# Second mixture of experts: up weights copied to fixed addresses, inner rows produced already turned

## The diff under test

Two pairs of SBUF tiles, `up_hi` and `up_lo`, hold one tile's up weights at fixed addresses. VectorE copies the high part (1024 elements a partition) and the first half of the low part (512), GpSimd the second half of the low part (512). The weights are then the stationary operand of the up products and the tile's rows the moving one, so that the inner rows come out turned, and the four transposes and their PSUM tiles go. GELU, the high part and the low part follow from SBUF. The first copies wait until all rows are scattered, since the new tiles lie where those rows lay; the row buffer is a tile of the stage before, and a part of it is zeroed by GpSimd there.

```diff
         @block.gpsimd
+            def copy_up(i):
+                if i >= ROUTED:
+                    return
+                wait(pool, up_ready, i - 1)
+                pool.tensor_copy(up_lo[i % 2][:, 512:W1], w_lo[:, bass.ds(of(i), 1), 512:W1].bitcast(F32)).then_inc(half_copied, 1)
+
             pool.wait_ge(words_ready, 2)
+            of = experts(nc, rt, mybir.EngineType.Pool)
+            pool.wait_ge(w_lo_ready, E)
+            pool.wait_ge(scattered, 16 * NT * TOP)
+            copy_up(0)
+            copy_up(1)
+            copy_up(2)
             for i in range(ROUTED):
...
                 pool.indirect_dma_start(target, bass.IndirectOffsetOnAxis(ap=rows[k][:, ID:ROW].bitcast(I32), axis=0),
                                         y[k], None, compute_op=ALU.add).then_inc(added[i % 2], 16)
+                copy_up(i + 3)
...
         @block.scalar
-                wait(act, h_turned, i - 1)
+                wait(act, h_lo_ready, i - 1)
                 act.activation(h[i % 2][:], u_ps[i % 2][:], ACT.Gelu_apprx_tanh).then_inc(h_ready, 1)
...
-                act.wait_ge(h_turned, i + 1)
+                act.wait_ge(h_ready, i + 1)
                 wait(act, down_ready, i - 1)
-                act.activation(h_hi[i % 2][:], h_ps[i % 2][:], ACT.Copy).then_inc(h_hi_ready, 1)
+                act.activation(h_hi[i % 2][:], h[i % 2][:], ACT.Copy).then_inc(h_hi_ready, 1)
...
         @block.vector
+            def copy_up(i):
+                if i >= ROUTED:
+                    return
+                wait(dve, up_ready, i - 1)
+                dve.tensor_copy(up_hi[i % 2], w_hi[:, bass.ds(of(i), 1), 0:W1].bitcast(F32))
+                dve.tensor_copy(up_lo[i % 2][:, 0:512], w_lo[:, bass.ds(of(i), 1), 0:512].bitcast(F32)).then_inc(copied, 1)
...
+            dve.wait_ge(scattered, 16 * NT * TOP)
+            copy_up(0)
             low(0)
+            copy_up(1)
             low(1)
+            copy_up(2)
             low(2)
             hidden_low(0)
             for i in range(ROUTED):
                 low(i + 3)
                 hidden_low(i + 1)
+                copy_up(i + 3)
                 wait(dve, added[i % 2], 16 * ((i - BUFS) // 2 + 1))
                 dve.wait_ge(down_ready, i + 1)
                 dve.tensor_scalar(y[i % BUFS], o_ps[i % 2][:, 0:D], rows[i % BUFS][:, bass.ds(of(i) + D, 1)], None, ALU.mult).then_inc(scaled, 1)
...
         @block.tensor
                 pe.wait_ge(x_lo_ready, i + 1)
+                pe.wait_ge(copied, i + 1)
+                pe.wait_ge(half_copied, i + 1)
                 wait(pe, h_ready, i - 1)
-                for c in range(DC):
-                    cols = slice(F2 * c, F2 * c + F2)
-                    high, low = (w[:, bass.ds(of(i), 1), cols] for w in (w_hi, w_lo))
-                    pe.matmul(u_ps[i % 2][:], x_hi[i % 2][:, c, :], high, start=(c == 0), stop=False)
-                    pe.matmul(u_ps[i % 2][:], x_hi[i % 2][:, c, :], low, start=False, stop=False)
-                    last = pe.matmul(u_ps[i % 2][:], x_lo[i % 2][:, c, :], high, start=False, stop=(c == DC - 1))
+                for f in range(FC):
+                    for c in range(DC):
+                        cols = slice(F2 * c + P * f, F2 * c + P * f + P)
+                        to = u_ps[i % 2][:, f, :]
+                        pe.matmul(to, up_hi[i % 2][:, cols], x_hi[i % 2][:, c, :], start=(c == 0 and f == 0), stop=False, skip_group_check=True)
+                        pe.matmul(to, up_hi[i % 2][:, cols], x_lo[i % 2][:, c, :], start=False, stop=False, skip_group_check=True)
+                        last = pe.matmul(to, up_lo[i % 2][:, cols], x_hi[i % 2][:, c, :], start=False, stop=(c == DC - 1), skip_group_check=True)
                 last.then_inc(up_ready, 1)
...
             for i in range(ROUTED):
                 turn_rows(i + 3)
                 up(i + 2)
-                turn_hidden(i + 1)
                 down(i)
```

More of the change, by code:

```diff
@@ L113, in place_tiles @@
         self.padding = sbuf(st, "rt_padding", [P, ROW])
-        self.all_rows = sbuf(st, "rt_rows", [P, NT, ROW])
-        self.rows = self.all_rows[:, 0:PAIR, :]
-        self.group_rows = [self.rows[:, GROUP * r:GROUP * (r + 1), :] for r in range(2)]
         self.rank = sbuf(st, "rt_rank", [P, PAIR, E])
@@ L136, in place_tiles, with hold_rows @@
         self.clear_at = sbuf(st, "rt_clear_at", [1, ROUTED], I32)
+    def hold_rows(self, sbuf, st, name):
+        self.all_rows = sbuf(st, name, [P, NT, ROW])
     def load(self, sp, aps, loaded):
@@ L908, in pair_attention_stage @@
     with ExitStack() as st:
+        rt.hold_rows(sbuf, st, "pa_rows")
         late = {e: [w2_hi[:, e, GROUP * D * r:GROUP * D * (r + 1)].bitcast(F32) for r in range(2)] for e in (4, 6, 7)}
@@ L938, in pair_attention_stage @@
                  "kv_ready q_ready kv_read q_read first_ready scores_ready exp_ready attn_ready proj_ready ha_ready summed logits_ready "
-                 "logits_read gate_exp_ready chosen_ready counted placed table_step table_ready slabs_ready stored padded w_hi_ready").split()
+                 "logits_read gate_exp_ready chosen_ready counted placed table_step table_ready slabs_ready stored padded w_hi_ready rows_zeroed").split()
         (first_added, second_added, step, first_turned, attn_turned, second_turned, lT_ready, attnT_ready, l2T_ready,
          kv_ready, q_ready, kv_read, q_read, first_ready, scores_ready, exp_ready, attn_ready, proj_ready, ha_ready, summed, logits_ready,
-         logits_read, gate_exp_ready, chosen_ready, counted, placed, table_step, table_ready, slabs_ready, stored, padded, w_hi_ready) = (
+         logits_read, gate_exp_ready, chosen_ready, counted, placed, table_step, table_ready, slabs_ready, stored, padded, w_hi_ready, rows_zeroed) = (
              sem("pa_" + n) for n in names)
@@ L1012, in scatter @@
             def scatter(g):
+                pool.wait_ge(rows_zeroed, 1)
                 pool.wait_ge(placed, g + 1)
@@ L1019, in _ @@
             power(0, 0)
+            pool.memset(rt.all_rows[:, :, DEST:ID], 0.0).then_inc(rows_zeroed, 1)
             power(0, 1)
@@ L1720, in second_mixture_stage @@
 def second_mixture_stage(nc, block, sbuf, psum, sem, keep, ln, routing, routed_rows, target):
-    ident, w_hi, w_lo, rows, rows_in, y, words_ready, w_lo_ready = keep
+    ident, w_hi, w_lo, rows, rows_in, y, words_ready, w_lo_ready, scattered = keep
     ln_w, ln_b, w_qkv = ln
@@ L1734, in second_mixture_stage @@
         h_lo = [sbuf(st, f"m2_h_lo{i}", [P, FC, P], F32R) for i in range(2)]
+        up_hi, up_lo = ([sbuf(st, f"m2_{n}{i}", [P, W1], F32R)[:] for i in range(2)] for n in ("up_hi", "up_lo"))
         x_ps = [psum(st, f"m2_x_ps{i}", [P, CW])[:, 0:D].rearrange("p (c n) -> p c n", c=DC) for i in range(2)]
         u_ps = [psum(st, f"m2_u_ps{i}", [P, FC, P]) for i in range(2)]
-        h_ps = [psum(st, f"m2_h_ps{i}", [P, FC, P]) for i in range(2)]
         o_ps = [psum(st, f"m2_o_ps{i}", [P, CW]) for i in range(2)]
         marks = sem("m2_marks")
-        x_turned, x_ready, x_hi_ready, x_lo_ready, up_ready, h_ready, h_turned, h_hi_ready, h_lo_ready, down_ready, scaled = (
-            sem("m2_" + n) for n in ("x_turned", "x_ready", "x_hi_ready", "x_lo_ready", "up_ready", "h_ready", "h_turned", "h_hi_ready",
+        x_turned, x_ready, x_hi_ready, x_lo_ready, up_ready, h_ready, copied, h_hi_ready, h_lo_ready, down_ready, scaled = (
+            sem("m2_" + n) for n in ("x_turned", "x_ready", "x_hi_ready", "x_lo_ready", "up_ready", "h_ready", "copied", "h_hi_ready",
                                      "h_lo_ready", "down_ready", "scaled"))
+        half_copied = sem("m2_half_copied")
         added = [sem(f"m2_added{i}") for i in range(2)]
@@ L1827, in hidden_low @@
                 dve.wait_ge(h_hi_ready, i + 1)
-                dve.tensor_tensor(h_lo[i % 2][:], h_ps[i % 2][:], h_hi[i % 2][:].bitcast(F32), ALU.subtract).then_inc(h_lo_ready, 1)
+                dve.tensor_tensor(h_lo[i % 2][:], h[i % 2][:], h_hi[i % 2][:].bitcast(F32), ALU.subtract).then_inc(h_lo_ready, 1)
             dve.wait_ge(words_ready, 2)
             of = experts(nc, rt, mybir.EngineType.DVE)
+            dve.wait_ge(w_lo_ready, E)
+            dve.wait_ge(scattered, 16 * NT * TOP)
+            copy_up(0)
             low(0)
+            copy_up(1)
             low(1)
+            copy_up(2)
             low(2)
@@ L1861, in up @@
                 pe.wait_ge(x_lo_ready, i + 1)
+                pe.wait_ge(copied, i + 1)
+                pe.wait_ge(half_copied, i + 1)
                 wait(pe, h_ready, i - 1)
-                for c in range(DC):
-                    cols = slice(F2 * c, F2 * c + F2)
-                    high, low = (w[:, bass.ds(of(i), 1), cols] for w in (w_hi, w_lo))
-                    pe.matmul(u_ps[i % 2][:], x_hi[i % 2][:, c, :], high, start=(c == 0), stop=False)
-                    pe.matmul(u_ps[i % 2][:], x_hi[i % 2][:, c, :], low, start=False, stop=False)
```

(9 more changed lines are left out.)

## The program it belongs to

```python
x = ln2_out.reshape(-1, H)
gate = jax.nn.softmax(jnp.einsum('th,eh->te', x, router_weight), axis=-1)
top_probs, top_idx = jax.lax.top_k(gate, TOP_K)
h_mid = jax.nn.gelu(jnp.einsum('th,ehf->etf', x, moe_w1))
expert_out = jnp.einsum('etf,efh->eth', h_mid, moe_w2)
moe_out = jnp.einsum('eth,et->th', expert_out, weights).reshape(S, B, H)
return hidden_after_attn + moe_out
```

## Where the time went without the edit

| | before |
|---|---|
| median of three runs | 1082.79 us |
| profiled execution | 1079.54 us, span 1077.8 us |
| mean granted TensorE clock, whole span | 0.921 |
| second mixture, about | 928 to 1078 us of the span |
| TensorE busy from 970 to 1000 us | 30.00 of 30.00 us |
| VectorE, ScalarE, GpSimd busy there | 14.05, 19.76, 14.38 us |
| start of one scatter-add to the next (1000.89, 1004.36 us) | about 3.46 us |
| GpSimd, subtraction of 128x768 f32 into fp32r (L399) | 1940 ns, mean of 8 |

### Its profile

The page is one execution under the profiler, slowest core; times in us unless marked ns, Lnnn a source line. Parts: engine busy times, 40 slices in busy tenths (PEclk is TensorE's granted clock), DMA queues, the critical chain, the costliest instruction groups (busy, mean ns, idle before and its releaser), DMA issues. The chain is left out here.

```text
span 1077.8 us, 22664 instructions
## 1 busy us (share of the span) xinstructions
PE 930.0 (86%) x6178; PEld 811.2 (75%) x6178; DVE 799.7 (74%) x2315; ACT 735.9 (68%) x1651; POOL 610.6 (57%) x745
## 2 busy tenths in 40 slices
PE   7899999999999999999999849678753882499996
PEld 5578888888888998988888637568752662399995
DVE  7579989899898998988888798465458776244443
ACT  2278888888888998989989656235564552466663
POOL 2368878777676676755555364544572147244444
PEclk8889999999999999999999969799976885699998
DMA  9166666667566666665666031348926013444453
GB/s 308 38 184 182 177 179 181 177 175 199 156 189 198 179 190 179 192 205 165 192 175 199 28 133 42 115 147 270 320 86 196 21 69 133 107 77 78 76 82 45
DMA packets 110549, 162.83 MB, mean 151 GB/s; under 512 B 15993, under 2 KB 84089, under 8 KB 109402
## 3 DMA queue, kind: packets, MB, share of 16 engines
q1 hardware_dynamic: 99272, 142.16, 44.6%
q0 software_dynamic: 10560, 19.18, 7.8%
q10 hardware_dynamic: 594, 0.04, 0.0%
HBM read 110.63 MB, written 25.53 MB: 126 GB/s over the span
## 5 line engine op out<-in xcount | busy, mean ns | idle before, releaser
L2154 POOL TENSOR_SCALAR probs<-probs,inv_sum 128x1024 f32<-128x1024 f32 (+3 forms) x128 | 301.4, 2368 | 172.9 <-DVE inv_sum L2305 172.9
L2287 DVE TENSOR_TENSOR pT_lo<-t_ps,pT_hi 128x512 fp32r<-128x512 f32 (+1 forms) x320 | 202.8, 634 | 21.1 <-ACT pT_hi L2182 20.6
L2200 ACT ACTIVATE probs<-probs,neg_max 128x1025 f32<-128x1025 f32 (+7 forms) x256 | 197.6, 772 | 29.9 <-DVE neg_max L2265 28.6
L2369 PE MATMUL t_ps<-ident,probs 128*128 128x128 f32 x1152 | 180.3, 275 | 1.1 <-DVE pT_lo L2287 1.1
L2182 ACT ACTIVATE pT_hi<-t_ps 128x512 fp32r<-128x512 f32 (+1 forms) x320 | 175.3, 549 | 6.4 <-PE t_ps L2369 3.2
L2389 PE MATMUL o_ps<-pT_hi,values 128*128 128x256 f32 x576 | 174.8, 323 | 5.3 <-DVE pT_lo L2287 3.5
L2265 DVE CUSTOM_DVE_ANT_0 probs<-s_ps,bias_set,neg_null 128x512 f32<-128x512 f32 (+3 forms) x256 | 164.3, 642 | 4.5 <-PE s_ps L2338 2.8
L2369 PEld LDWEIGHTS t_ps<-ident,probs 128*128 128x128 f32 x1152 | 142.2, 141 | 31.3 <-DVE pT_lo L2287 3.1
L2390 PE MATMUL o_ps<-pT_lo,values 128*128 128x256 f32 x576 | 150.2, 280 | 0.0
L2337 PE MATMUL s_ps<-k_hi,q_hilo 128*128 128x512 f32 (+3 forms) x384 | 143.1, 373 | 4.7 <-DVE neg_max L2265 1.5
L2338 PE MATMUL s_ps<-k_lo,q_one 128*128 128x512 f32 (+3 forms) x384 | 134.4, 350 | 0.0
(11 more groups left out here) (348 smaller groups left out, 2135.3 us busy)
## 6 DMA issues: line engine op xcount, KB each, us to landing
bias_set<-bias_dram SPq DMA_DIRECT2D x16, 1024.0 KB, 5.4
bias_set<-bias_dram SPq DMA_DIRECT2D x16, 896.0 KB, 5.4
bias_set<-bias_dram SPq DMA_DIRECT2D x16, 768.0 KB, 4.9
bias_set<-bias_dram SPq DMA_DIRECT2D x16, 640.0 KB, 4.7
q_hilo<-q_hi SPq DMA_DIRECT2D x128, 64.0 KB, 2.0
q_hilo<-q_lo SPq DMA_DIRECT2D x128, 64.0 KB, 2.0
q_one<-q_hi SPq DMA_DIRECT2D x128, 64.0 KB, 2.0
bias_set<-bias_dram SPq DMA_DIRECT2D x16, 512.0 KB, 5.5
```

The source lines that it names most:

```text
L2154: last = pool.tensor_scalar(keys, keys, inv_sum[:, x.set, unit, h:h + 1], None, ALU.mult)
L2200: act.activation(p, p, ACT.Exp, scale=-1.0, bias=neg_max[:, x.set, row.unit, h:h + 1], accum_out=row_sum[:, x.set, row.unit, h:h + 1]).the ...
L2287: dve.tensor_tensor(pT_lo[n % 3][:, 0:count, :], t_ps[TURNS["slot", n] % 3][:, 0:2 * P * count].rearrange("p (n q) -> p n q", n=count), pT ...
L2369: last = pe.transpose(t_ps[at % 3][:, P * (2 * m + h):P * (2 * m + h) + P], probs_row(x, row, h)[:, 1 + P * (k + m):1 + P * (k + m) + P], ...
```

## A guess before measuring

The prediction took a ring of waits in the second mixture as the bound: 7.2 us plus 3.5 of up products, 10.7 us instead of 3.46 over some 36 tiles, 260 us more, so 1340 us, range 1265 to 1420.

## Measured

Change in run time: +29.3%.

After the change the kernel takes 1400.39 us (median of four runs, 1397.67 to 1402.35), against 1084.16 us for the kernel before in the same comparison: a ratio of 1.293, with a 95% interval of 1.2867 to 1.2993. It is 316 us slower. The profiled execution has a span of 1400.2 us and a mean granted clock of 0.803 (0.921 before).

A forecast was written before the change was run, and what follows sets the result against it.

The forecast's parts named there:

- a ring of waits: Second mixture: up, GELU, remainder, copy, scale, scatter and copy stand in one ring, 10.7 us a tile instead of 3.46.
- That the up products can't run ahead: Second mixture: GpSimd copies low weights for tile i+3 only after issuing tile i's scatter-add, so up(i+3) waits.
- The length of the ring without the up products: Second mixture, up's end to next up: 1.8, 1.3, 0.5, 0.8, 1.75, about 1.0; 7.2 us in all.
- The up products in the ring: Up products of a second-mixture tile: between 2.7 and 5.3 us by granted clock, 3.5 taken.
- The sum: Second mixture: ring of 10.7 us instead of 3.46 over some 36 tiles, 260 us more; 1340 us predicted.
- TensorE's own work: Second mixture: up stage grows from 1.4 to about 2.7 us, 0.44 goes; alone 4.3 us a tile instead of 3.46.
- The strongest way to a kernel that isn't slower: Second mixture: copies run ahead, pairs 0.06 us apart; 3.2 us a tile, 1073 us; faster 0.02, within 2% 0.03.

## Review

### Why the prediction was right, and which terms were off

**The main cause is a ring of waits.** The change puts GpSimd's copy of a later tile's up weights behind the scatter-add of an earlier tile, and VectorE's copies ahead of the scaling which that scatter-add needs. Up products, GELU, high part, remainder (the low part of the inner rows), VectorE's copies, scaling, scatter-add and GpSimd's copy thus follow one another in a circle, each link held by a wait or by the order of its engine's program, and a tile takes one full turn, 11.4 us on average, where it took 3.47 us of pure TensorE work. With both copies moved ahead in their engines' order, and nothing else changed, the kernel took 1132.2 instead of 1400.4 us, which gives back 268 of the 316 us lost. GpSimd's copy moved alone gave back 191 of them.

**That the up products can't run ahead** was the step that carried the forecast, and it held: the trace after shows up products waiting for GpSimd's copy in 36 of 39 tiles, 133.0 us in total.

**The length of the ring without the up products** was forecast as 7.2 us and measured 6.6. VectorE's two copies took 1.1 us (0.68 and 0.42, overlapping slightly) instead of 1.3. GpSimd began its copy 1.0 us after the scatter-add began, though the scatter-add's row is 1.57 us long; the sum had taken its 1.75 us in full. GpSimd's copy took 1.19 us, with 0.25 more until TensorE went on; the sum had 1.0, less than the 1.3 us that 512 elements come to in proportion to the row it named (768 elements in 1.94 us).

**The up products in the ring** are the term that was mis-sized: 3.5 us taken, 5.4 measured. The forecast gave 2.7 to 5.3 us for them, named a granted clock of 0.58 from a stretch in which TensorE worked a third of the time, and yet took a value nearer to the full clock, with no reason given; 2.7 us at 0.58 would be 4.7. The granted clock was 0.60 from 1000 to 1100 us, and in the turn read from the trace (1100.58 to 1112.54 us) the up products stood 0.21 us apart, where they are 0.11 apart at 2.4 GHz: the lower level, 1.2 GHz. TensorE was busy 70% of that window and not the 40% of the forecast, as its products took longer, and it stood idle 3.5 us ahead of the up stage. With that gap filled by idle transposes the granted clock was 1.00 from 1050 to 1100 us, the products stood 0.11 us apart, and the kernel took 1309.2 us, 91 less. The Trainium skill, in "TensorE: Matmul & The Clock Gate", section "What's actually happening", puts it so: "the default state is throttled, and activity releases the throttle"; the trace agrees, 0.60 without the fill and 1.00 with it.

**The sum** came out 60 us too low, 1340 instead of 1400, inside its range of 1265 to 1420. It was 260 us, 7.2 us more a tile over 36 tiles; the profiled executions show 8.0 us more over 38 intervals, 303 us, so 43 us were missed there. The two errors within a turn, 0.6 us too long and 1.9 too short, partly cancel, which was luck. The rest of the miss is the later first scatter-add, 19.9 us, for which the sum had nothing (63 us in all by the profiled executions, 60 by the times).

**TensorE's own work** was forecast to grow from 3.46 to 4.3 us a tile, because 24 products of 128 columns replace six of 512 and four transposes. With the ring broken a tile took 4.34 us. Even with the waits in good order the change loses, 1132.2 against 1086.6 us (ratio 1.0407, interval 1.0329 to 1.0486).

**The strongest way to a kernel that isn't slower**, as the prediction named it, asked for copies that run ahead and for products on the same weights 0.06 us apart. The first was absent in the change; where it was put in, the spacing was 0.11, also within pairs on the same weights. The 3.2 us a tile named for it does not follow from its terms either: eight products at 0.06 and sixteen at 0.11 make 2.2 us of up products and 3.8 us a tile, some 15 us more than before over the 39 tiles.

**What was not forecast:** the later first scatter-add has two parts. The stage's first row loads start at 936.6 instead of 926.4 us. With four other kernels that contain the change they start between 933.1 and 936.6, so 7 to 10 us belong to the stage before it, where the row buffer was moved. One of GpSimd's last scatters there waits 3.8 us for its places, where before each of the last fifteen followed the one ahead of it after 0.3 us; no run separated why, and this part stays open. The other part, 9.7 us, lies behind the loads: from them to the first scatter-add it is 25.2 us, against 15.5 before. With the wide products put back over the copied weights it is 15.8, and with both copies moved ahead still 25.2; so it goes with the 24 narrow products of each of the first tiles, for which the granted clock was 0.50 from 936 to 950 us (1.00 before).

### What to carry to other kernels

When a helper copy is added to an engine's program, ask which wait stands just ahead of it in that engine's order: a copy for tile i+3 placed behind the store of tile i ties the two, although the copied weights have two buffers. Follow the releasers around; if they come back to the first engine, the time of a tile is the sum of the ring and not the busiest engine's work. And where TensorE falls idle in each turn, as it did here with 0.60 granted, count its products at the lower clock.

### What the runs showed of the hardware that was not expected

- Products of 128 columns in fp32r with a new weight load each go 0.11 us apart at the full clock, down products of 256 columns 0.12: half the columns save next to nothing. Loads and products are paired one to one here. The Trainium skill, in "TensorE: Matmul & The Clock Gate", section "LDWEIGHTS (loading the stationary operand)", gives a load's time as its columns over 1.2, which for 128 columns comes to an estimate of 107 ns. The loads stand 0.11 us apart here, near that, but the row of each is 0.19 us long, and no run separates the load from the product.
- A copy of 1024 f32 elements a partition into fp32r took VectorE 0.68 us, as long as a subtraction of two tiles of 512 (0.69).
- Adding work made the kernel faster: 36 useless transposes a tile took it from 1400.4 to 1309.2 us. In the turns read, the up products went from 5.4 to 2.9 us, with the granted clock at 1.00, and the rest of the turn stayed nearly as it was, 6.6 and 6.4 us.
